# Early-fusion embedding and Mamba block: the order of the pieces within a pipelined step

## What was changed

The order of the pieces in a step changes; the arithmetic does not. Mixing (`O`) comes first, the gate half of the projection (now `Z0..Z2`) next to it, and the input half (`M0..M2`) moves to slot 15 of the preceding step, in "front". The patch embedding takes one bank (`P0`) and one VectorE instruction rather than two. On ScalarE the logarithm moves a slot earlier and the second norm, the hidden drains and the gelu a slot or two later, so that a slot holds at most one such burst. Some GpSimd pieces move with them.

```diff
-FRONT = {"P": 2, "T": 2}
-AHEAD = {"M": 6, "X": 2, "D": 3}
+FRONT = {"P": 1, "T": 2, "M": 3}
+AHEAD = {"Z": 3, "X": 2, "D": 3}
-ORDER = (["M0", "M1", "M2", "O0", "O1", "M3", "M4", "M5", "X1", "X0", "D0", "D1", "D2", "U0", "U1"]
-         + [f"F{m}" for m in range(6)] + ["P0", "P1", "G0", "G1", "T0", "T1"])
+ORDER = (["O0", "O1", "Z0", "Z1", "Z2", "X1", "X0", "D0", "D1", "D2", "U0", "U1"] + [f"F{m}" for m in range(6)]
+         + ["P0", "G0", "G1", "T0", "T1", "M0", "M1", "M2"])
...
 # ScalarE
-                    if j == 0 and s.ahead:
-                        if s.behind:
-                            act.wait_ge(fold_done, c.count(UNITS, 3 * QUADS))
-                        gates(range(0, 3))
                     if j == 1 and s.ahead:
                         if s.behind:
                             act.wait_ge(y_read, c.count(KD, KD))
-                        gates(range(3, 6))
+                        gates(a, "Z", KD)
...
-                    if j == 5 and s.behind:
-                        normalise(c, 2, res, xn2, xn2_done)
...
-                    if j == 6 and s.behind:
-                        turned("U", x2T)
-                    if j == 6 and s.ahead:
                         act.wait_ge(sp_act, a.count(4, 1))
                         nc.scalar.activation(th[:, KD:2 * KD], th[:, 0:KD], ACT.Identity, bias=1.0).then_inc(sp_act, 1)
+                    if j == 6 and s.ahead:
                         act.wait_ge(sp_act, a.count(4, 2))
                         nc.scalar.activation(corr[:], th[:, KD:2 * KD], ACT.Copy, bias=-1.0).then_inc(sp_act, 1)
-                    if j == 7 and s.ahead:
                         nc.scalar.preload_act_table_set("natural_log")
...
+                    if j == 7 and s.behind:
+                        normalise(c, 2, res, xn2, xn2_done)
                     if j == 8 and s.behind:
+                        turned("U", x2T)
+                    if j == 9 and s.behind:
                         hidden(range(0, 3))
-                    if j == 9 and s.behind:
+                    if j == 10 and s.behind:
                         hidden(range(3, 6))
-                    if j == 10 and s.behind:
+                    if j == 11 and s.behind:
                         nc.scalar.preload_act_table_set("gelu_apprx_tanh_and_others")
...
-                    if j == 12 and s.front:
+                    if j == 13 and s.front:
                         normalise(f, 0, h[:, f.par], xn[:, f.par], xn_done)
                     if j == 14 and s.front:
                         turned("T", xT)
+                    if j == 15 and s.front:
+                        if s.scan:
+                            act.wait_ge(fold_done, s.batch.count(UNITS, 3 * QUADS))
+                        gates(f, "M", 0)
...
 # TensorE
-                    if j == 0 and s.ahead:
-
-                        wait_drained(pe, s, 2)
-                        wait_drained(pe, s, 1)
-                        project(range(0, 3), w_in, xT, "M")
-                    if j == 1 and s.behind:
+                    if j == 0 and s.behind:
                         pe.wait_ge(y_read, c.count(KD, KD))
                         to_tokens("O", yz, w_out, KD, 0)
                         to_tokens("O", yz, w_out, KD, 1)
-                    if j == 1 and s.ahead:
-                        project(range(3, 6), w_in, xT, "M")
+                    if j == 0 and s.ahead:
+                        project("Z", range(3), w_in, xT, KD)
...
-                    if j == 6 and s.behind:
+                    if j == 8 and s.behind:
                         pe.wait_ge(xn2_done, c.count(3, 3))
                         turn("U", xn2)
-                    if j == 8 and s.behind:
+                    if j == 9 and s.behind:
...
-                        project(range(0, KH // 2), w0, x2T, "F")
-                    if j == 9 and s.behind:
-                        project(range(KH // 2, KH), w0, x2T, "F")
-                    if j == 9 and s.front:
+                        project("F", range(0, KH // 2), w0, x2T)
+                    if j == 10 and s.behind:
+                        project("F", range(KH // 2, KH), w0, x2T)
+                    if j == 11 and s.front:
...
-                    if j == 11 and s.behind:
+                    if j == 12 and s.behind:
                         pe.wait_ge(gelu_done, c.count(1, 1))
                         to_tokens("G", gT, w1, KH, 0)
-                    if j == 12 and s.behind:
+                    if j == 13 and s.behind:
                         to_tokens("G", gT, w1, KH, 1)
-                    if j == 13 and s.front:
+                    if j == 14 and s.front:
                         pe.wait_ge(xn_done, f.count(3, 3))
                         turn("T", xn[:, f.par])
+                    if j == 15 and s.front:
+                        wait_drained(pe, s, "T0")
+                        wait_drained(pe, s, "T1")
+                        project("M", range(3), w_in, xT)
...
 # VectorE
-                    if j == 2 and s.behind:
+                    if j == 1 and s.behind:
                         mixed()
...
-                    if j == 11 and s.front:
-                        embed()
                     if j == 12 and s.scan:
                         gate(s.batch, 1)
-                    if j == 13 and s.behind:
+                    if j == 12 and s.front:
+                        embed()
+                    if j == 14 and s.behind:
                         output()
```

More of the change, by code:

```diff
@@ L413, in step @@
                 if s.front and load:
-                    bank, uses = s.work("P1")
+                    bank, uses = s.work("P0")
                     wait_sp(filled[bank], uses + 1)
@@ L529, in step @@
                         drive(a, n - UNITS)
-                    if j == 3 and s.behind:
+                    if j == 2 and s.behind:
                         norm(c, 1)
-                    if j == 4 and s.front:
+                    if j == 3 and s.front:
                         wait_alone(pool, txt_copied, f.count(1, 0))
@@ L541, in step @@
                                                 bounds_check=NB * NTXT - 1, oob_is_err=False).then_inc(tok_in, 16)
+                    if j == 4 and s.front:
+                        wait_alone(pool, tok_in, f.count(16, 16))
+                        pool.indirect_dma_start(txt_emb[:], None, emb_d,
+                                                bass.IndirectOffsetOnAxis(ap=txt_tok[:, 0:1], axis=0),
+                                                bounds_check=V - 1, oob_is_err=False).then_inc(emb_in, 16)
                     if j == 5 and s.behind:
@@ L546, in step @@
                                                 ALU.add).then_inc(h2b_done, 1)
[L547 to L551, removed]
                     if j == 7 and s.ahead:
@@ L565, in step @@
                     if j == 9 and s.scan:
-                        wait_drained(pool, s, 4)
-                        wait_drained(pool, s, 3)
+                        wait_drained(pool, s, 7)
+                        wait_drained(pool, s, 6)
                         nc.gpsimd.tensor_tensor(h_post[:, b.par], h[:, b.par], beta[:, None, :].broadcast_to([P, 3, C]),
@@ L613, in step, with gates @@
                 f, a, c = s.batch.plus(2), s.batch.plus(1), s.batch.plus(-1)
[L615 to L619, removed]
+                def gates(of, item, first):
+                    for m in range(3):
+                        bank = wait_filled(act, s, f"{item}{m}")
+                        nc.scalar.activation(xz[:, of.par, first + m, :], bank[:, 0:NTOK], ACT.Copy)\
+                            .then_inc(drains(s, f"{item}{m}"), 1)
                 def hidden(names):
@@ L648, in step @@
                             act.wait_ge(y_read, c.count(KD, KD))
-                        gates(range(3, 6))
+                        gates(a, "Z", KD)
                     if j == 2 and s.ahead:
                         nc.scalar.preload_act_table_set("silu_and_others")
-                        wait_drained(act, s, "M4")
-                        wait_drained(act, s, "M5")
+                        wait_drained(act, s, "Z1")
+                        wait_drained(act, s, "Z2")
                         nc.scalar.activation(xz[:, a.par], xz[:, a.par], ACT.Silu).then_inc(silu_done, 1)
@@ L742, in step, with project @@
                 f, a, c = s.batch.plus(2), s.batch.plus(1), s.batch.plus(-1)
-                def project(names, weights, x, width):
+                def project(item, names, weights, x, first=0):
                     for m in names:
-                        bank, full = begin(s, f"{width}{m}")
+                        bank, full = begin(s, f"{item}{m}")
+                        n0 = (first + m) * P
                         for k in range(2):
-                            last = nc.tensor.matmul(bank[:, 0:NTOK], weights[:, k, m * P:(m + 1) * P], x[:, k, :],
+                            last = nc.tensor.matmul(bank[:, 0:NTOK], weights[:, k, n0:n0 + P], x[:, k, :],
```

(25 more changed lines are left out.)

## The computation

```python
h = patches(x) @ conv_w + conv_b + pos              # 196 tokens
h = concat([h, emb[rosa(x_txt)]])                   # + 128 tokens
xn = layernorm(h)
xp, z = split(xn @ W_in)                            # input half, gate half: 384 each
xp = silu(xp); x_dbl = xp @ W_x
dt = softplus(x_dbl[:, :48] @ W_dt + b_dt); B, C = split(x_dbl[:, 48:])   # 16 states
s[t] = exp(dt[t] * A) * s[t-1] + (dt[t] * xp[t]) * B[t]     # scan over 324 tokens
y = (sum_n(s * C) + D_skip * xp) * silu(z)
h = h + layernorm(xn + y @ W_out) * gamma + beta
h = h + gelu(layernorm(h) @ W0.T + b0) @ W1.T + b1
```

## Baseline

| | us |
|---|---|
| time, median of 3 runs (5193.49 to 5195.48) | 5194.81 |
| profiled execution, its own time | 5196.58 |
| span of the profile | 5194.8 |
| TensorE matmul (PE) busy | 3767.8 (73%) |
| VectorE (DVE) busy | 4159.4 (80%) |
| ScalarE (ACT) busy | 3242.2 (62%) |
| GpSimd (POOL) busy | 3564.3 (69%) |
| mean granted TensorE clock, share of full speed | 0.823 |

### Its profile

The page is one execution under the profiler, slowest core; times in us unless marked ns, Lnnn a source line. Parts: engine busy times, 40 slices in busy tenths (PEclk is TensorE's granted clock), DMA queues, the critical chain, the costliest instruction groups (busy, mean ns, idle before and its releaser), DMA issues.

```text
span 5194.8 us, 64160 instructions
## 1 busy us (share of the span) xinstructions
PE 3767.8 (73%) x16549; PEld 2076.8 (40%) x16549; DVE 4159.4 (80%) x4216; ACT 3242.2 (62%) x5765; POOL 3564.3 (69%) x2529
## 2 busy tenths in 40 slices
PE   3677777777777777777777777777777777777775
PEld 2244344344343343443443433443443443443433
DVE  5778878878878877888888888888788788788776
ACT  1566666666666666666666666666666666666663
POOL 3767677677677677677677676676676776776773
PEclk9788888888888888888888888888888888888887
DMA  2233233232232232232232232231332332322220
GB/s 58 102 101 103 74 100 101 76 100 92 85 100 84 93 100 81 96 100 77 94 107 72 95 111 69 97 111 66 100 105 72 100 101 76 100 93 83 96 86 20
DMA packets 194639, 464.60 MB, mean 89 GB/s; under 512 B 30357, under 2 KB 103892, under 8 KB 194608
## 3 DMA queue, kind: packets, MB, share of 16 engines
q1 hardware_dynamic: 189008, 463.57, 27.2%
q0 software_dynamic: 5600, 0.67, 0.1%
HBM read 388.14 MB, written 82.18 MB: 91 GB/s over the span
## 4 chain that ended last, share of the span: by engine, by line
PE 41%; DVE 30%; ACT 17%; issue 11%; DVEq 1%; POOL 0%; ACTq 0%; DMA 0%; SPq 0%; POOLq 0%
PE work L748 16%; DVE states L932 14%; PE work L767 9%; ACT states L602 7%; PE y_ps L736 7%; DVE big L942 5%; PE work L816 5%; DVE res L983 5%; PE y_ps L735 2%; DVE stats L922 2%; ACT xn L609 2%; ACT L687 2%; ACT L683 2%; DVE res L988 1%; ACT th L679 1%
## 5 line engine op out<-in xcount | busy, mean ns | idle before, releaser
L517 POOL TENSOR_TENSOR big<-big,bcr 128x972 f32<-128x972 f32 x1024 | 2305.5, 2254 | 755.6 <-DVE states L932 703.8
L932 DVE TENSOR_TENSOR_SCAN states<-states,big 128x972 f32<-128x972 f32 x1024 | 2233.2, 2181 | 189.4 <-ACT states L602 174.3
L602 ACT ACTIVATE states<-big,A 128x324 f32<-128x324 f32 x3072 | 1471.6, 522 | 816.7 <-DVE big L942 813.9
L736 PE MATMUL y_ps<-big,fold 128*32 128x324 f32 x6144 | 1026.7, 523 | 436.3 <-DVE big L942 436.3
L942 DVE TENSOR_TENSOR big<-states,bcr 128x972 f32<-128x972 f32 x1024 | 1190.0, 1162 | 62.3 <-issue 0.3
L748 PE MATMUL work<-x2T,w 96*128 96x324 f32 x1536 | 547.7, 506 | 331.7 <-ACT gT L624 331.1
L748 PE MATMUL work<-xT,w_in 96*128 96x324 f32 x1536 | 652.1, 594 | 12.2 <-ACT xz L618 9.6
L736 PEld LDWEIGHTS y_ps<-big,fold 128*32 128x32 f32 x6144 | 225.2, 119 | 1009.6 <-DVE big L942 631.7
L748 PEld LDWEIGHTS work<-x2T,w 96*128 96x128 f32 x1536 | 310.0, 213 | 547.7 <-ACT gT L624 364.1
L748 PEld LDWEIGHTS work<-xT,w_in 96*128 96x128 f32 x1536 | 387.4, 259 | 265.2 <-issue 169.3
L618 ACT ACTIVATE xz<-work 128x324 f32<-128x324 f32 x384 | 167.4, 436 | 460.9 <-PE work L748 460.9
(11 more groups left out here) (123 smaller groups left out, 4441.3 us busy)
## 6 DMA issues: line engine op xcount, KB each, us to landing
big<-dt_blocks SPq DMA_DIRECT2D x256, 486.0 KB, 5.2
big<-u_blocks SPq DMA_DIRECT2D x256, 486.0 KB, 4.5
bcr<-bc_rows SPq DMA_DIRECT2D x128, 648.0 KB, 5.0
img<-img_dram SPq DMA_DIRECT2D x64, 588.0 KB, 7.2
u_blocks<-u SPq DMA_DIRECT2D x256, 121.5 KB, 3.9
dt_blocks<-dt SPq DMA_DIRECT2D x256, 121.1 KB, 2.4
out_dram<-obuf SPq DMA_DIRECT2D x64, 147.0 KB
out_dram<-obuf SPq DMA_DIRECT2D x64, 96.0 KB
```

The costliest lines, as they stand in the source:

```text
L517: nc.gpsimd.tensor_tensor(rows3(dBx[:, r, :]), rows3(u_rep[:, chunk, :]), bcr[:, b.par, 0, q, None, :].broadcast_to([P, ROWS, NTOK]), ALU. ...
L602: last = nc.scalar.activation(states[:, buf, t], dt_rep[:, chunk, t], ACT.Exp, scale=A[:, e, q:q + 1])
L736: last = nc.tensor.matmul(y[BLOCK * i:BLOCK * i + BLOCK, :], fold[:], prod[:, j % PRODS, r * NTOK:(r + 1) * NTOK], start=False, stop=(q == ...
L932: nc.vector.tensor_tensor_scan(states[:, buf, 0:UNIT], states[:, buf, 0:UNIT], dBx[:, j % DRIVES, :], 0.0, ALU.mult, ALU.add).then_inc(sca ...
```

## Timing with the edit

New time over old: 1.0067, so slower.

The kernel took 5231.3 us (5220.63 to 5235.57, four runs) against 5195.15 us before: ratio 1.0067, 95% interval 1.0049 to 1.0084. It is slower by 0.7%; the forecast was 4895 us.

The account below looks back on a forecast made before the run. VectorE was taken to bound the kernel; its waits were to fall from 11.4 to about 6.5 us a step, 4.9 us over some 62 full steps, about 300 us, giving 4895 us, range 4750 to 5060.

Parts of the forecast that it names:

- the embedding: VectorE's wait for the patch embedding, a slot later and in one bank: about 3 us of 6.3 a step stay.
- the seam between two steps: Gate behind last sums and third input projection, whose bank ScalarE drains late: waits roughly 1.5 to 4 us.
- the decays: VectorE's waits for ScalarE's decays in a step: about 2 us left for them.
- Mixing itself: Mixing matmuls no longer queue behind the input projection: most of VectorE's 2.44 us wait goes.
- the earlier logarithm: ScalarE's logarithm with two table loads, said to move two slots earlier; it had delayed the bank drains before the embedding.
- The start of the sum: VectorE's waits in one step before the change, for decays, embedding and mixing: 11.4 us together, what the change can win.
- The slower outcome: Whole input half at lower clock, ScalarE's drains between; seam, embedding, late decays cost about 12.5 us a step; chance 0.07.

Follow-up runs that it names:

- both put back: Kernel after the change, with the input half back behind mixing and the second norm and what follows it in their former slots: 4979.0 us.

## Afterwards

### Why the prediction was wrong

The forecast was 4895 us, by about 4.9 us a step to be won from VectorE's waits. The kernel took 5231.3 us, 0.7% slower than before: these waits went from 12.9 to 13.9 us a step, where the forecast had 11.4 become 6.5. Three terms of the 6.5 were each over 2 us too small: the embedding (3 counted, 5.5 measured together with the gate that now takes its wait), the seam between two steps (1.5 and 3.7) and the decays (2 and 4.1).

**The main cause is the move of the input half of the projection to the end of the preceding step.** There TensorE runs it ahead of the last sums of that step, and VectorE's last gate (its product of those sums with silu(z)) waits for them, 3.7 us a step where it had waited not at all. With the input half alone put back behind mixing, and the rest of the change kept, that wait was gone and the kernel took 4987.2 us: 244 us less than after the change, and 4.0% less than before it. With the second norm and what follows it put back alone it took 49 us less than after the change. The result lies 336 us above the forecast; with the input half put back 92 us of that remain.

- *The seam was foreseen, but its mechanism was not the one that held, and the sum took it too small.* The prediction had the third input projection wait for a bank that ScalarE drains only after a decay, gave the gate 1.5 to 4 us and counted 1.5, the end that goes with the twelve matmuls at the higher clock. That term of the sum failed. The trace shows the matmuls running without a gap: a 5.58 us run from 2593.84, at a granted clock of 0.63, the sums behind it, a gate that waits 3.06 us. What holds the gate is this run time, largely at the lower clock, 3.1 to 4.9 us of wait over the steps. A wait for the bank (0.60 us) showed only with shortened patch matmuls, where the input half ran at the higher clock and the gate waited 1.88 us, not far from the 1.5 counted.
- *The place in the queue is what costs.* With the last sums put ahead of the input half, and the input half still ahead of mixing, the gate did not wait, mixing waited 4.2 us and the kernel took 5188.5 us. Before the change mixing had waited 2.9 us for the same reason; the change moved that cost from mixing to the gate and made it larger.
- *Mixing itself went as forecast:* its wait fell from 2.9 to 0.5 us a step.
- *The embedding's wait was mis-sized.* About 3 us were to stay; 5.5 us stayed, now ahead of the gate of slot 12, out of 7.5 us for embedding and gate before. The step that failed was to take the earlier logarithm as freeing TensorE. The logarithm stands one slot earlier (6 rather than 7), not the two that the prediction says, and the change also put the second norm behind it, which the prediction left out, so that TensorE idled 6.05 us and then ran transposes, hidden projections, patches and sums in one piece into that gate. With the norm and what follows it put back, this gate waited 1.93 us, but the decays waited 6.7 us instead of 4.1, and the kernel took 5182.2 us. With a copy in place of the logarithm and its two table loads of 1.28 us the kernel took 4977.0 us. So the stretch is one chain through ScalarE and TensorE, and a new order within it mostly renames the wait. The Trainium skill, "ScalarE: Activation LUTs", section "What ACT_TABLE_LOAD costs", gives about 1283 ns for a table load; the trace agrees with 1.28 us.
- *The decays (ScalarE's `exp`, which a scan needs) were mis-sized:* about 2 us were left for VectorE's wait for them, and it was 4.1 us: in one step 1.85 us behind the logarithm and 1.90 us between the drains of the hidden projections.
- *The start of the sum was short.* The 11.4 us of waits before left out 1.2 us at the gate of slot 12 and 0.4 us at the second piece of mixing. Counted in, they would have made the forecast still faster.
- *The odds were too sure.* The slower outcome was named, with the input half at the lower clock in front of the seam and ScalarE's drains between, at 5260 us, and given a chance of 0.07. The lower clock came, a wait for the drains did not. Both times of the twelve matmuls, 3.44 and 6.77 us, were at hand and gave the 1.5 to 4 us; the sum took the lower end, though the input half was the piece that had taken 6.77 us before, behind idle times of TensorE of 2.62 and 2.07 us.

How much of the 244 us belongs to the 3.7 us wait alone stays open. With the input half back the step is 4.3 us shorter, and VectorE waits 4.0 us less in it: 3.7 at the gate and 1.3 at the decays, against 1.0 more at mixing. But shorter patch matmuls alone and no logarithm alone also gave a step 4.3 us shorter, and without the logarithm the last gate still waited 3.4 us a step. So the single terms can't simply be added, and a kernel as fast as 4977.0 us can hold most of that wait.

### What to carry to other kernels

A piece taken off one wait has to be followed to the next thing that the waiting engine needs from the same queue: here twelve matmuls in front of mixing became twelve matmuls in front of the sums. Price such a run at the clock that the trace grants at that place, looking at what TensorE does just ahead of it. And a burst that is moved within a chain through two engines has to be summed along the chain; the wait in front of one instruction says little of what is won by removing it.

### What the runs showed of the hardware that was not expected

After the change the clock falls just ahead of the seam. The granted clock was 1.00 from 2575 to 2585 us, in a solid run of TensorE; from 2588 to 2600.2 us, with idle times of 2.05, 0.20 and 0.86 us ahead of the input half, it was 0.72 on average, a mix of its two levels. There the input half took 5.58 us in this step, against 3.44 us for the twelve matmuls of the gate half, of the same shape, at the higher clock before the change. The Trainium skill, "TensorE: Matmul & The Clock Gate", section "What's actually happening", says that the array's clock has two levels, 1.2 and 2.4 GHz, set by how busy the engine has been; the trace agrees, with 0.50 from 2515 to 2525 us and 1.00 from 2605 to 2615 us.

The lengths of the steps cluster. Means over 24 steps in the middle of each trace, with VectorE's waits per step between 400 and 4800 us:

| kernel | step, us | waits, us |
|---|---|---|
| before | 78.51 | 12.9 |
| sums ahead of the input half | 78.51 | 13.0 |
| second norm put back | 78.62, in cycles of four | 12.9 |
| after | 79.36, in cycles of four | 13.9 |
| input half put back | 75.09 | 9.9 |
| both put back | 75.09 | 9.7 |
| shorter patch matmuls | 75.09 | 9.5 |
| no logarithm | 75.09 | 9.8 |

The last four kernels had four different edits, two of them without cutting any work, and end in steps of the same length to 0.01 us. With the input half put back the matmuls of mixing run slowly in every step (they took 5.08 and 5.11 us in two steps on end, against 3.19 us in most steps after the change), so a wait that is removed can come back as matmuls at the lower clock. The kernel before and the one with the sums ahead likewise share a length. That the clock holds the step at these lengths would fit, but no run tested it.
